# Key rotation moved forward, the causal mask in sixteen tiles, and two operations of the cross-attention reordered in a one-core decoder layer

### What is the reference?

```python
x = x + self_attn(layernorm(x), Wq, Wk, Wv, Wo)           # 16 heads of 32, causal
x = x + cross_attn(layernorm(x), ctx, pos, pos, Wq2, Wkv2, Wout2, bout)  # 32 heads of 16
x = x + ffn(layernorm(x), wq_gate, s_gate, wq_up, s_up, wq_down, s_down)

def self_attn(x, Wq, Wk, Wv, Wo):
    q, k, v = rope(heads(x @ Wq.T)), rope(heads(x @ Wk.T)), heads(x @ Wv.T)
    s = einsum("bhqd,bhkd->bhqk", q, k) / sqrt(32)
    s = where(tril, s, -inf)
    return merge(softmax(s) @ v) @ Wo.T

def cross_attn(x, ctx, pos, ctx_pos, Wq, Wkv, Wout, bout):   # ctx: 128 x 256 per sequence
    q = axial_rope(heads(x @ Wq), pos)
    k, v = split(ctx @ Wkv)
    k = axial_rope(heads(k), ctx_pos)
    return merge(softmax(q @ k.T / sqrt(16)) @ v) @ Wout + bout

def ffn(x, ...):                                             # 512 -> 1408 -> 512
    w = (wq - 128) * scale[:, None]                          # for gate, up and down
    return (silu(x @ w_gate.T) * (x @ w_up.T)) @ w_down.T
```

### What does the change do?

- Keys of the next sequence (`rope("k1")`) are rotated right behind those of the context, ahead of the second layer norm; their transpose on TensorE stands ahead of the transposes of the probabilities of `2b`; their copy to `kT1` goes from VectorE, at the end of the turn, to ScalarE. The two scratch buffers of the rotations are dealt out anew.
- The mask is added by sixteen matmuls with 32x32 weights and 512 columns, in place of four with 128x128 weights and 512 columns. The mask tile is laid out anew for this, in four selects on GpSimd in place of one.
- The reciprocals of the row sums of the cross-attention are transposed behind the second half of the products with V (`attend2("2b")`), no longer ahead of them. ScalarE copies them after the first bank of exponentials; VectorE takes the reciprocals ahead of the even copies.
- The context keys are projected behind the transposes of probabilities `2a` and of the queries, no longer ahead of the output projection `o1`. GpSimd does its small step of the layer norm ahead of the sum of the context keys.

```diff
         cxT_h, cxT_l = sb("cxT_h", [P, CKT, P], fp32r), sb("cxT_l", [P, CKT, P], fp32r)
         rope_buf = sb("rope_buf", [P, 6, D])
         RA = {n: rope_buf[:, j, :] for j, n in enumerate(("q1", "k1", "q2", "k2"))}
-        RB = {n: rope_buf[:, 4 + j % 2, :] for j, n in enumerate(("q1", "k1", "q2", "k2"))}
+        RB = {n: rope_buf[:, 4 + j, :] for n, j in (("q1", 0), ("k1", 1), ("q2", 1), ("k2", 0))}
         qT1, kT1 = sb("qT1", [P, KT, P]), sb("kT1", [P, KT, P])
         qT2, kT2 = sb("qT2", [P, KT, P]), sb("kT2", [P, KT, 2, P])
         v1 = sb("v1", [P, D])
...
         cn_hi = {n: sem(f"ctxn{n}_hi_ready") for n in (1, 2)}
         cn_lo = {n: sem(f"ctxn{n}_lo_ready") for n in (1, 2)}
         x1_r, x1b_r, x2_r, x2_out = sem("x1_ready"), sem("x1_bout_ready"), sem("x2_ready"), ffn["x2_out"]
-        dstep = sem("vector_small_step")
+        dstep, gate = sem("vector_small_step"), sem("tensor_gate")
         aggr = sem("vector_aggregates")
 
         f_xn, f_w = sem("ffn_x2_loaded"), [sem(f"ffn_piece{n}_loaded") for n in range(HEAD)]
...
             pool.wait_ge(c_zero, 7)
             pool.affine_select(out=ident[:, :], in_=ident[:, :], compare_op=ALU.not_equal, fill=1.0,
                                base=0, pattern=[[-1, P]], channel_multiplier=1).then_inc(c_ready, 1)
-            pool.affine_select(out=causal[:, :, :], in_=causal[:, :, :], compare_op=ALU.is_ge, fill=NEG,
-                               base=0, pattern=[[0, G], [-1, P]], channel_multiplier=1).then_inc(c_ready, 1)
+            for r in range(G):
+                rows = slice(32 * r, 32 * (r + 1))
+                pool.wait_ge(c_ready, r + 1)
+                pool.affine_select(out=causal[rows, :, :], in_=causal[rows, :, :], compare_op=ALU.is_ge, fill=NEG,
+                                   base=0, pattern=[[32, G], [-1, P]], channel_multiplier=1).then_inc(c_ready, 1)
+            pool.wait_ge(c_ready, G + 1)
             pool.affine_select(out=ident_b[:, :], in_=ident_b[:, :], compare_op=ALU.not_equal, fill=1.0,
                                base=0, pattern=[[-1, P]], channel_multiplier=1).then_inc(c_ready, 1)
 
...
                 if nx is not None and cq is not None:
                     rope_sum("q1", nx)
                 if sq is not None:
+                    rough_rstd(2, sq)
                     if cq is not None:
                         rope_sum("k2", sq)
-                    rough_rstd(2, sq)
 
                 if nx is not None and sq is not None:
                     rope_sum("k1", nx)
...
                 return last
 
             def scores1():
-                for c in range(G):
-                    nc.tensor.matmul(S[c][:, :], ident_b[:, :], causal[:, :, :].rearrange("p g k -> p (g k)"),
-                                     start=True, stop=False, skip_group_check=True)
+                for j in range(G):
+                    for c in range(G):
+                        rows = slice(32 * c, 32 * (c + 1))
+                        nc.tensor.matmul(S[c][32 * j:32 * (j + 1), :], ident_b[rows, rows], causal[rows, j, :].unsqueeze(1).to_broadcast([32, G, P]),
+                                         start=True, stop=False, skip_group_check=True)
                 for j in range(KT):
                     for c in range(G):
                         rows = slice(DK1 * c, DK1 * (c + 1))
...
                 if has_s:
                     pe.wait_ge(rT_r["q1"], sq + 1)
                     pe.wait_ge(rT_r["k1"], sq + 1)
+                    pe.sem_inc(gate, 1)
                     scores1()
                 if is_first(sq):
                     pe.wait_ge(v1_r, 1)
...
                     pe.wait_ge(cxT_lo, 1)
                     project(PB, cxT_h, cxT_l, "kv2", CKT, slice(0, D), fresh=True).then_inc(pj["k2"], 1)
                 if has_o:
+                    attend2("2b")
                     pe.wait_ge(rb_r[2], oq + 1)
                     if has_c:
                         pe.wait_ge(zT_hi[2], cq + 1)
                         pe.wait_ge(zT_lo[2], cq + 1)
                     transpose4(TC, columns(rbc2[:, :, :].rearrange("p h d -> p (h d)"))).then_inc(ri_d[2], 1)
-                    attend2("2b")
                 if has_c:
                     pe.wait_ge(zT_hi[2], cq + 1)
                     project(PA, z2T_h, z2T_l, "q2", KT, lo_ready=(zT_lo[2], cq + 1), fresh=is_first(cq)).then_inc(pj["q2"], 1)
...
                     attend1()
                 if has_n and has_c:
                     project_q1(nx)
+                if has_s:
+                    pe.wait_ge(cn_r[1], sq + 1)
+                    project(PC, cn_h, cn_l, "o1", KT, lo_ready=(cn_lo[1], sq + 1), fresh=is_first(sq)).then_inc(pj["o1"], 1)
+                if has_c:
+                    transpose_prob("2a", cq)
+                if has_n:
+                    pe.wait_ge(rot["q1"], nx + 1)
+                    transpose4(PA, columns(RA["q1"])).then_inc(rT_d["q1"], 1)
                 if has_s and has_c:
                     pe.wait_ge(cxT_lo, sq + 1)
                     pe.wait_ge(riT_r[1], sq + 1)
                     project(TC, cxT_h, cxT_l, "kv2", CKT, slice(0, D)).then_inc(pj["k2"], 1)
-                if has_s:
-                    pe.wait_ge(cn_r[1], sq + 1)
-                    project(PC, cn_h, cn_l, "o1", KT, lo_ready=(cn_lo[1], sq + 1), fresh=is_first(sq)).then_inc(pj["o1"], 1)
-                if has_c:
-                    transpose_prob("2a", cq)
-                if has_n:
-                    pe.wait_ge(rot["q1"], nx + 1)
-                    transpose4(PA, columns(RA["q1"])).then_inc(rT_d["q1"], 1)
 
                 if has_c:
                     collect("2a", cq)
...
                     if is_first(sq):
                         pe.wait_ge(riT_r[1], 1)
                     transpose4(TC, columns(RA["k2"])).then_inc(rT_d["k2"], 1)
-                if has_c:
-                    transpose_prob("2b", cq)
                 if has_n:
                     pe.wait_ge(rot["k1"], nx + 1)
                     transpose4(PA, columns(RA["k1"])).then_inc(rT_d["k1"], 1)
+                if has_c:
+                    transpose_prob("2b", cq)
                 if nz is not None:
                     pe.wait_ge(v1_r, nx + 1)
                     transpose_z1(nz)
...
                         last = nc.tensor.transpose(FZ[k][:, s * P:(s + 1) * P], ffn["xn"][:, s, k * P:(k + 1) * P], ident[:, :])
                     last.then_inc(f_zT, 1)
 
-            pe.wait_ge(c_ready, 3)
+            pe.wait_ge(c_ready, 6)
             transpose_z1(0)
             schedule(turn, pe.Fori)
 
...
                 act.wait_ge(zT_d[1], q + 1)
                 nc.scalar.activation(flat(z1T_h), PC[:, :], ACT.Copy).then_inc(zT_hi[1], 1)
 
-            def exponentials(u, q):
+            def exponentials(u, q, banks=range(G)):
                 rs = (rsum1, rsum2)[kind(u) - 1]
-                if u != "2b":
+                if u != "2b" and 0 in banks:
                     wait(act, ri_r[kind(u)], q)
-                for c in range(G):
+                for c in banks:
                     act.wait_ge(nmax_r[kind(u)], G * nth(u, q) + c + 1)
                     for i in range(G):
                         h = head(u, c, i)
...
                     for k in range(KT):
                         act.wait_ge(f_zT, k + 1)
                         nc.scalar.activation(ffn["zT_h"][:, k, :], FZ[k][:, :], ACT.Copy).then_inc(f_zTh, 1)
+                if has_s:
+                    exponentials("1", sq, (0,))
                 if has_o:
                     act.wait_ge(ri_d[2], oq + 1)
                     nc.scalar.activation(rT2[:, :], TC[:, :], ACT.Copy).then_inc(riT_r[2], 1)
                 if has_s:
-                    exponentials("1", sq)
+                    exponentials("1", sq, (1, 2, 3))
                 if has_c:
                     act.wait_ge(pj["v2"], cq + 1)
                     v2p = TC[:, :].rearrange("p (g a d) -> p g a d", a=2, d=DK2)
...
                 if has_n:
                     act.wait_ge(pj["v1"], nx + 1)
                     nc.scalar.activation(v1[:, :], PC[:, :], ACT.Copy).then_inc(v1_r, 1)
+                if has_n:
+                    act.wait_ge(rT_d["k1"], nx + 1)
+                    nc.scalar.activation(flat(kT1), (TC if is_first(nx) else PA)[:, :], ACT.Copy).then_inc(rT_r["k1"], 1)
                 if is_first(nx):
                     nc.scalar.activation(tables[:, 1:2], mhalf_c[:, 0:1], ACT.Exp)
                 if has_c:
...
                     act.wait_ge(zT_d[2], sq + 1)
                     nc.scalar.activation(flat(z2T_h), TC[:, :], ACT.Copy).then_inc(zT_hi[2], 1)
 
-            act.wait_ge(c_ready, 3)
+            act.wait_ge(c_ready, 6)
             nc.scalar.activation(tables[:, 0:1], mhalf_c[:, 0:1], ACT.Sin)
             z1T_high(0)
             split_high(EARLY[:1])
...
                 dve.wait_ge(pj[n], q + 1)
                 wait(dve, rT_d[n], q)
                 if n == "q1":
-                    wait(dve, rot["q2"], q - 1)
```

(54 more changed lines are left out.)

### What did one profiled run look like?

One profiled execution on the slowest core, in us unless ns is written; L12 is line 12 of the kernel. 1 busy time (PEld: TensorE's weight loads), 2 busy tenths in 40 slices (PEclk: granted clock), 3 DMA queues, 4 the chain that ended last, 5 costly groups with the idle time before them and its releaser, 6 DMA issues. The chain is left out here.

```text
span 1812.1 us, 36475 instructions
## 1 busy us (share of the span) xinstructions
PE 1692.1 (93%) x12704; PEld 1371.3 (76%) x12736; DVE 1160.2 (64%) x2143; ACT 966.2 (53%) x3792; POOL 487.1 (27%) x470
## 2 busy tenths in 40 slices
PE   5799999999999999999999999997799999999997
PEld 4677777777777777777777777775588888888885
DVE  7677777777777777777777777765564343444432
ACT  4466666666666666666666666665542222222221
POOL 3333333333333333333333333332001110110111
PEclk8999999999999999999999999998899999999999
DMA  5010010011010010100110100111422101110110
GB/s 199 16 41 29 28 34 28 28 41 37 28 34 28 28 50 28 34 28 28 44 34 28 34 28 28 37 50 37 130 85 70 70 9 61 69 67 2 69 47 24
DMA packets 55094, 80.93 MB, mean 45 GB/s; under 512 B 4880, under 2 KB 25488, under 8 KB 55056
## 3 DMA queue, kind: packets, MB, share of 16 engines
q1 hardware_dynamic: 55056, 80.43, 13.7%
HBM read 63.63 MB, written 16.78 MB: 44 GB/s over the span
## 5 line engine op out<-in xcount | busy, mean ns | idle before, releaser
L687 ACT ACTIVATE prob<-bank,nmax 128x128 f32<-128x128 f32 x1536 | 538.8, 406 | 105.7 <-DVE nmax L853 105.7
L687 ACT ACTIVATION_READ_ACCUMULATOR prob<-bank,nmax 128x1 f32 x1536 | 377.8, 246 | 0.0
L853 DVE TENSOR_REDUCE nmax<-bank 128x4 f32<-128x512 f32 x384 | 241.0, 684 | 95.9 <-PE bank L491 71.0
L1183 PE MATMUL fbank<-shared,piece_hi 128*128 128x512 f32 x1152 | 280.3, 394 | 0.0
L1183 PEld LDWEIGHTS fbank<-shared,piece_hi 128*128 128x128 f32 x1152 | 215.8, 187 | 53.2
L384 POOL TENSOR_TENSOR rope_buf<-rope_buf 128x512 f32<-128x512 f32 x128 | 171.0, 1336 | 309.5 <-DVE rope_buf L810 309.1
L469 PE MATMUL bank<-shared,z1T_h 128*128 128x512 f32 x768 | 205.3, 409 | 4.4 <-ACT shared L670 2.6
L1335 DVE SCALAR_TENSOR_TENSOR h<-fbank,su_c,sil 128x512 f32<-128x512 f32 x88 | 66.0, 750 | 206.8 <-PE fbank L1183 198.7
L454 PE MATMUL bank<-ident,prob 128*128 128x128 f32 x1536 | 188.7, 276 | 8.8 <-ACT prob L687 8.8
L694 ACT ACTIVATE probT<-bank 128x512 f32<-128x512 f32 x192 | 115.4, 601 | 134.1 <-PE bank L454 134.0
L454 PEld LDWEIGHTS bank<-ident,prob 128*128 128x128 f32 x1536 | 173.4, 142 | 17.2 <-ACT prob L687 12.5
(11 more groups left out here) (157 smaller groups left out, 2920.9 us busy)
## 6 DMA issues: line engine op xcount, KB each, us to landing
xA<-in_x SPq DMA_DIRECT2D x32, 256.0 KB, 2.9
xB<-in_x SPq DMA_DIRECT2D x32, 256.0 KB, 2.8
x_scratch<-x SPq DMA_DIRECT2D x32, 256.0 KB, 2.0
shared_loaded<-x_scratch SPq DMA_DIRECT2D x8, 1024.0 KB, 7.7
xr<-x_scratch SPq DMA_DIRECT2D x8, 1024.0 KB, 5.6
out<-xr SPq DMA_DIRECT2D x8, 1024.0 KB, 4.3
cx<-in_ctx SPq DMA_DIRECT2D x32, 128.0 KB, 2.2
range_window<-in_wg SPq DMA_DIRECT2D x27, 112.0 KB, 2.0
```

Of the source, the lines that this page charges most:

```text
L687: last = nc.scalar.activation(prob[:, c, i, :], S[c][:, i * P:(i + 1) * P], ACT.Exp, bias=nmax[:, c, i:i + 1], accum_out=rs[:, h:h + 1])
L853: nc.vector.tensor_reduce(out=nmax[:, c, :], in_=S[c][:, :].rearrange("p (g k) -> p g k", g=G), op=ALU.max, axis=AX, negate=True).then_inc ...
L1183: last = nc.tensor.matmul(dst[:, :], w[:, k, cols], z[:, k, :], start=(n == 0), stop=(n == len(passes) * KT - 1))
```

### How fast was the old version?

| | |
|---|---|
| median of 3 runs | 1814.92 us (1813.42 to 1815.06) |
| profiled execution, its own time | 1813.92 us |
| span of the profile | 1812.1 us |
| PE, PEld busy | 1692.1 us (93%), 1371.3 us (76%) |
| DVE, ACT, POOL busy | 1160.2 us (64%), 966.2 us (53%), 487.1 us (27%) |
| one turn in the middle (600.00 to 638.30 us): PE busy | 36.37 of 38.30 us |
| the same turn: DVE, ACT, POOL busy | 28.38, 25.02, 13.41 us |
| granted clock, 110 to 1158 us | 1.00 |

### What did the forecast say?

TensorE was taken to bound the attention stage, busy 36.37 of 38.30 us a turn; 0.70 + 0.34 + 0.20 + 0.35 = 1.6 us a turn, 50 us over about 31 turns, less about 1 us at the start, gave 1765 us, range 1752 to 1779.

### What happened to the run time?

The kernel now needs 2.5% less time.

The kernel took 1768.42 us (median of four runs, 1767.95 to 1769.33) against 1814.75 us for the kernel before on the same chip: a ratio of 0.9747, with a 95% interval of 0.973 to 0.9764, or 46.3 us less.

A forecast was written before the change was run, and what follows sets the result against it.

The forecast's parts named there:

- the transposes of the reciprocals behind the products with V: TensorE, attention turn: the 0.75 us wait for GpSimd's spread goes, as products needing nothing new run first; 0.70 us saved.
- The context key projection: TensorE, between the transposes and the second half of the context scores: covers the wait for ScalarE's last copy, 0.34 us a turn.
- The mask: TensorE, ahead of the scores: sixteen small matmuls with overlap in place of four taking about 1.0 us; 0.35 us counted.
- The way to a slower kernel: Mask matmuls do not overlap: 3.7 us in place of 1.0 a turn, kernel about 1860 us; chance of slower 0.05.
- The three extra selects on GpSimd: At the kernel's start: laying out the mask tile in more selects loses about 1 us.
- The key chain: Next turn's scores wait 0.54 us for the key copy, about 0.23 us of it unrecorded mask matmul; 0.2 us saved.
- the moved rotation, transposes and copy: Attention turn: the moved rotation and transposes and ScalarE's additional copy fall into slack; no cost counted.

### Why was the prediction right, and where its terms were wrong?

The kernel was forecast at 1765 us, in a range of 1752 to 1779 us, and took 1768.42 us against 1814.75 us. The gain of 46.3 us was forecast as 50 us, from four terms of 1.6 us together in each turn (with these 50 us off and 1 us for the start on, the sum is nearer to 1766 us); a turn of the attention stage got 1.47 us shorter, 36.83 in place of 38.30 us. Two of the four terms were off, in opposite directions, so the closeness of the sum is luck.

- **What bounds the kernel.** The forecast was that TensorE bounds the attention stage, so that what it stops waiting for shortens the turn. That held: 27 turns x 1.47 us = 40 us of the gain lie in the like turns of the loop and the rest at its ends, while the FFN stage kept its length of 517 us.

- **The main cause: the transposes of the reciprocals behind the products with V.** In the kernel before, TensorE waited 0.75 us in each turn until GpSimd had spread the reciprocals of the row sums over the columns of their heads. This wait was forecast to go, worth 0.70 us, and it went. The stretch of TensorE's turn from the self-attention scores to the query projection went from 3.49 to 2.53 us, with 0.11 us lost in the next one, so 0.85 us net. Its real weight is larger than its own wait. With the whole reciprocal part undone and all else kept, the kernel took 1813.71 us (ratio to before 0.9997): 45.3 of the 46.3 us are gone. There the wait for the spread grew from 0.75 to 1.19 us. By the trace VectorE and GpSimd set the time of the spread, and TensorE waited away most of what it had saved just ahead of it on the mask (0.44 of 0.60 us). In five turns the granted clock also fell behind that wait, which made each 1.5 us longer. The rest of the change still shortened the other turns by 0.37 us, which these five and the ends of the stage took back. The prediction summed the four terms as if they were independent. Undone one at a time, the parts are worth 45.3, 15.8, 11.3 and 1.9 us, 74 us together and not 46.3 us, so they are not. The order on TensorE is enough for this part: with VectorE's reciprocal alone put back to the end of the turn the kernel took 1770.76 us. Whether the early reciprocal alone would be enough too was not tried; in the kernel after its spread ends 0.56 us before the scores start, which speaks for it.

- **The context key projection.** TensorE waited 0.34 us in each turn for ScalarE's last copy of probabilities, and the projection, moved in ahead of that wait, was forecast to cover it. The stretch got 0.42 us shorter, and with this part undone the kernel took 1779.69 us, 11.3 us more, with a wait of 11.8 us over the run back in the trace.

- **The mask, mis-sized.** It was counted as 0.35 us, between no gain (only tiles on different rows overlap) and 0.5 us. The sixteen matmuls of 32x32 weights and 512 columns take 0.37 us together, one every 23 ns, and the four of 128x128 weights took 0.97 us. So tiles that share rows overlap too. With the mask alone undone the turn took 0.59 us more and the kernel 1784.23 us, 15.8 us more. The Trainium skill, "TensorEngine Tiling (Array Packing)", section "Tiling Modes", says that the array divides into 16 tiles of 32x32 which operate independently. The trace agrees, with the 0.37 us for all sixteen. The way to a slower kernel, sixteen matmuls one behind the other in 3.7 us, did not come about. The three extra selects on GpSimd, counted as 1 us at the start, made the first scores 1.2 us later (26.36 in place of 25.17 us).

- **The key chain, the step that failed.** The forecast was that the wait of the next scores for the key copy would shrink by 0.2 us, and that the moved rotation, transposes and copy would fall into slack. The wait went from 0.31 to 0.72 us, a loss of 0.41 us. VectorE does have slack over the turn (28.50 us busy of 36.83 us), but none at this place: after the change it works without a pause for the 6.7 us ahead of the scores. The key copy did leave the end of its turn, but the rotation of the next key now runs straight ahead of the second layer norm, so that the norm meets GpSimd's sum of the rotated key. One of its steps, a product of two 128x1 columns in SBUF, took 1.03 us in place of 0.16 us and ended with GpSimd's sum to 0.01 us; everything behind it on VectorE came later, last of all its copies of transposed probabilities, for which the scores then waited. Another 0.20 us of the wait comes from VectorE's reciprocal, which now stands ahead of these copies and was counted at nothing: with the reciprocal alone put back the wait was 0.52 us. With the layer norm alone moved ahead of the row maxima, away from GpSimd's sums, the step took 0.16 us, no wait was recorded ahead of the mask, the turn fell to 36.22 us and the kernel took 1748.62 us (ratio to before 0.9635), about 20 us less. That move takes the norm's own 1.09 us out of the crowded stretch along with the 0.87 us of stall, of which about 0.8 us together were of use; that the stall alone would do is read from the trace and was not tried. With the key part alone undone the kernel took 1770.32 us, the same within the noise: the step was stalled there too (1.04 us), beside GpSimd's sum of the context key, whose rotation was moved ahead of the norm as well. So the key part as made brought about 2 us or nothing, and either moved rotation stalls the norm.

- **Why the stall.** The Trainium skill, "SBUF — State Buffer", section "SBUF: two separate sides", says that VectorE and GpSimd share one pair of ports under an exclusive lock, which a VectorE instruction with two SBUF inputs takes against a GpSimd instruction that reads SBUF, and that the loser is blocked for the whole instruction. The traces agree: the product with two SBUF inputs waited out GpSimd's sum, and the step just ahead of it, which has one and also ran during the sum, took its usual 0.15 us. That such an instruction loses when it starts second was seen here in two places only, beside the sum of the next key and beside that of the context key.

Against the forecast of a turn, the mask brought 0.25 us more, the key chain 0.61 us less (with the 0.20 us of the reciprocal in it), and the other two terms 0.15 and 0.08 us more: together 0.13 us less. That is why a sum with wrong terms came within 4 us.

### What carries over to other kernels?

When an engine's waits are summed, ask for each whether its releaser is set by the saving or by another engine's chain; a saving just ahead of a wait of the second kind can be waited away, as 0.44 of the 0.60 us were here, until work is put into that wait. Slack over a whole turn says nothing of the stretch that work is moved into: VectorE was idle for 8.3 us of a turn and for none of the 6.7 us ahead of the scores. Before moving a VectorE step with two SBUF inputs, look at what GpSimd does at the new place: a step of 0.16 us took 1.03 us here, until GpSimd's instruction ended, and the cure was to move the step. When a wait changes its releaser but not its length, follow that releaser's engine back for the one step whose duration has changed.

### What did the runs show of the hardware?

- A VectorE product of two 128x1 columns in SBUF took 1.03 us while a GpSimd sum of 128x512 ran, and 0.16 us elsewhere; a step with one SBUF input took 0.15 us in both places.
- Sixteen bf16 matmuls with 32x32 weights and 512 columns took 0.37 us at a granted clock of 1.00; four with 128x128 weights took 0.97 us, of which 0.23 us are the place of one that is not in the trace.
- With the reciprocal part undone TensorE waited 1.19 us in every turn of the loop, and in five of the turns, each the fifth behind the last, the granted clock fell from 1.00 (2.4 GHz) to half (1.2 GHz; means of 0.61 and 0.54 in two windows of 2 us) as the wait ended, before it was 1.00 again. With waits of 0.75 us and less at that place no such turn was seen in the loop. What sets apart the five turns from the others with the same wait was not tried.
